# Two softmax reductions on VectorE: minimum and b2 in one operation with an accumulator output

## The chip, the cores and the metric

The kernel runs on the eight cores of one Trainium2 chip. Each core works by itself, without exchange: core 2b + h gives the 512 tokens of half h of sequence b. The metric is the device time of one execution on the slowest core, in microseconds. TensorE does matmuls (PE in the profile, its weight loads PEld), VectorE (DVE), ScalarE (ACT) and GpSimd (POOL) do the rest, and SyncE (SP) and ScalarE issue the transfers. The engines run their own lists of instructions and wait for one another on semaphores.

## The reference

An attention-like layer and a mixture of experts, both behind a normalization and with a residual sum. What the change touches is the first layer, for each of the four sequences of 1024 tokens with 128 features. The reference reshapes nothing here: T is the sequence that comes in.

```python
x = L0_attn_x                                    # (4, 1024, 128)
h = tanh(einsum('btd,ed->bte', layernorm(x), W1) + b1_)
s = einsum('bte,oe->bto', h, W2) + b2_           # one score per token
m = max(s, axis=1, keepdims=True)
e = exp(s - m)
num = cumsum(e * layernorm(x), axis=1)
den = cumsum(e, axis=1)
x = x + num / den
x = x + ffn(layernorm(x))                        # 16 experts, the best 8 gated, and a shared expert
```

A constant that is added to all scores of a sequence leaves e as it is, since m takes it too.

## The kernel before, in words

A core loads all eight 128-token tiles of its sequence (four pieces of two tiles, the own half last) and needs all eight scores, since the maximum goes over the whole sequence. The tokens are normalized (xn), turned by TensorE (ps_xnt), multiplied by W1 (ps_hid) and sent through tanh by ScalarE (hid). The score products (helper `score`, L653) use negated W2, so ps_score holds minus the score without b2: 128 partitions by eight tiles. The maximum of the scores is therefore a minimum here.

It is found in two steps, with TensorE between them. VectorE reduces the eight columns of each partition to one (low_row, L446). TensorE multiplies low_row, broadcast to 128 columns, by the identity (L676), so that every partition of ps_top holds the 128 values. VectorE reduces those to one (neg_top, L449) and makes the bias of the exponential from it (weight_bias, L451): neg_top minus b2 plus b2. ScalarE then forms the weights, exp(-ps_score + weight_bias) (L255).

From the weights on, VectorE multiplies xn by them (xw, L456) and sums them, TensorE makes the prefix of the other half (L682) and turns xw (L687), and scans over the tokens on VectorE give numerators (num_t, L481) and denominators. Then come the residual sum (att, L490), the second normalization (xf, L504), the gating, and the expert products (L741, L742, L745 with the weights split in a high and a low part, L810 to L814 for the way down), which make up the second half of the time.

Each engine's list is written out by hand in its own block, and nothing reorders it. On TensorE the helper `keep_warm` (L630) puts matmuls on constant data between the real ones: two between the scores and L676, and four (WARM_WEIGHT) between L676 and L682. GpSimd's subtractions for the low parts of the expert weights (L338) are held until xw is done; the casts for their high parts are on ScalarE behind the exponential (L263 to L267). Each operation of VectorE that reads what VectorE has just written waits for a semaphore first; neg_top_dve is the one between L449 and L451.

Of the kernel before, what the change touches and what calls it, by code (L numbers as in the profile page):

```python
# [7 lines left out]
P = 128  # L8
CORES = 8
OWN = B * T // CORES  # L10
TILES = OWN // P
# [26 lines left out]
def attention_moe_kernel(nc: bass.Bass, x, small, gate_w, pair_select, gate_up, down_w, out):  # L38
# [3 lines left out]
    ALU = mybir.AluOpType  # L42
    ACT = mybir.ActivationFunctionType
    AX = mybir.AxisListType

    ctx = ExitStack()
    with ctx:
        def sb(name, shape, dt=f32):
            return ctx.enter_context(nc.sbuf_tensor(name, shape, dt))

        def word(ap):
# [11 lines left out]
        b2_col = columns[:, B2:B2 + 1]  # L63
# [7 lines left out]
        weight_bias = sb("weight_bias", [P, 1])  # L71
# [26 lines left out]
        xnt = sb("xnt", [P, 2 * TILES * P])  # L98
        hid = sb("hid", [P, 2 * TILES * P])
        neg_score = sb("neg_score", [P, 2 * TILES])  # L100
        low_row = sb("low_row", [P, 1])
        neg_top = sb("neg_top", [P, 1])
        weight = sb("weight", [P, 2 * TILES])
        prefix = sb("prefix", [P, 1])
        before = sb("before", [P, TILES])
# [45 lines left out]
        ps_score = bank[0][:].rearrange("p (t r) -> p t r", t=2 * TILES)  # L151
        ps_top, ps_prefix, ps_den = bank[1], bank[2], bank[3]
# [11 lines left out]
        names = """w1_in columns_in gate_w_in select_in gu_in_a gu_in_b dn_in  # L164
            minus_half_set ones_set zeros_set warm_set pool_ones_set ident_set upto_set negated
            spread1_set stats1_set rstd1_set shift1_set xn_act xn_dve xnt_ps xnt_act xnt_dve hid_ps hid_set
            score_ps low_set top_ps neg_top_dve neg_top_set weight_set prefix_set sums_dve sums_set xw_set prefix_ps xwt_ps
            den_ps inv_den_set num_set num_ps att_set
            spread2_set stats2_set rstd2_set norm2_dve norm2_set half_inv_set xf_set xft_ps xft_hi_set xft_lo_set
            gw_dve gw_n2_set gw_inv_set gw_diag_set gwt_ps gwt_dve gwt_set select_set  # L170
# [4 lines left out]
        s = {n: ctx.enter_context(nc.semaphore(n)) for n in names}  # L175
# [200 lines left out]
        def _(dve):  # L376
# [64 lines left out]
            for k in range(2):  # L441
# [1 line left out]


            dve.wait_ge(s["score_ps"], 1)
            nc.vector.tensor_reduce(low_row[:], ps_score[:, :, 0], AX.X, ALU.min).then_inc(s["low_set"], 1)  # L446

            dve.wait_ge(s["top_ps"], 1)
            nc.vector.tensor_reduce(neg_top[:], ps_top[:, 0:P], AX.X, ALU.min).then_inc(s["neg_top_dve"], 1)  # L449
            dve.wait_ge(s["neg_top_dve"], 1)  # L450
            nc.vector.tensor_scalar(weight_bias[:], neg_top[:], b2_col, b2_col, ALU.subtract,  # L451
                                    ALU.add).then_inc(s["neg_top_set"], 1)
            dve.wait_ge(s["weight_set"], 1)
            for p in range(2):
                own = slice(TILES + p * PIECE_TILES, TILES + (p + 1) * PIECE_TILES)
# [458 lines left out]
```

## Time and profile before

| what | us |
|---|---|
| median of three timed runs | 47.85 (47.69 to 47.87) |
| the profiled execution | 47.49 |
| its span on the slowest core, core 3 | 45.5 |
| spans of all cores | 44.7 to 45.5 |
| VectorE busy in that span | 29.5 |
| ScalarE busy in that span | 22.3 |

The span goes from the first to the last instruction of the core; the time of an execution holds some 2 us more around it. Busy shares are averages over stages that have different limits, so the order of the waits in a stage says more than they do. The ends of matmuls are modelled, and neighbouring ones overlap in the rows.

### The profile page before, as it was taken

How to read it: one execution, taken by the hardware profiler on the slowest of the kernel's cores; microseconds unless marked ns; L12 is line 12 of the kernel's file. 1: busy time of each engine (PE TensorE's matmuls, PEld its weight loads, DVE VectorE, ACT ScalarE, POOL GpSimd, SP SyncE). 2: the span in 40 equal slices, each digit the busy share in tenths (PEclk: the TensorE clock that was granted, in tenths of full speed). 3: DMA queues.
4: the chain of work that ended last, by engine and by line, in shares of the span. 5: the costliest groups of instructions: out<-in, count | busy, mean ns of one | idle time of the engine just before them, and what ended most of it. 6: DMA issues, size and time to landing. Idle time of an engine off the chain costs nothing.

```text
span 45.5 us, 730 instructions; the slowest of 8 cores (44.7 to 45.5 us)
## 1 busy us (share of the span) xinstructions
PE 40.2 (88%) x229; PEld 30.6 (67%) x229; DVE 29.5 (65%) x102; ACT 22.3 (49%) x45; POOL 27.5 (61%) x36
## 2 busy tenths in 40 slices
PE   0999997998999899978999999999999999999400
PEld 0332364996739768718998788778888989899200
DVE  2309898940149899997349999899933955575300
ACT  0066407866019999224029389087805949143100
POOL 4963946094001996752920089999999999990000
PEclk9999999999999999999999999999999999999999
DMA  0199599997200000000000000000000000000060
GB/s 0 38 310 164 113 353 210 292 291 269 100 4 0 0 0 0 22 0 0 0 0 0 0 0 0 0 0 0 0 0 0 0 0 0 14 0 0 5 218 7
DMA packets 1667, 2.74 MB, mean 60 GB/s; under 512 B 336, under 2 KB 1248, under 8 KB 1664
## 3 DMA queue, kind: packets, MB, share of 16 engines
q1 hardware_dynamic: 1056, 2.29, 18.0%
q10 hardware_dynamic: 608, 0.40, 2.7%
q8 instruction: 2, 0.03, 0.3%
q14 instruction: 1, 0.01, 0.0%
HBM read 2.44 MB, written 0.26 MB: 59 GB/s over the span
## 4 chain that ended last, share of the span: by engine, by line
PE 76%; DVE 10%; ACT 3%; issue 2%; POOL 2%
PE bank L630 13%; PE bank L745 9%; PE bank L741 9%; PE bank L742 9%; PE bank L647 5%; PE bank L814 5%; PE bank L788 4%; PE bank L810 4%; PE bank L811 4%; PE bank L653 3%; PE bank L682 3%; DVE att L490 2%; DVE bn L384 2%; POOL rstd L350 2%; PE bank L639 1%
## 5 line engine op out<-in xcount | busy, mean ns | idle before, releaser
L630 PE MATMUL bank<-warm 128*128 128x512 bf16 x29 | 9.9, 478 | 1.1 <-DVE warm L378 1.1
L372 POOL TENSOR_TENSOR h_lo<-hfull,h_hi 128x512 fp32r<-128x512 f32 x7 | 8.9, 1298 | 0.1
L338 POOL TENSOR_TENSOR gu_lo<-gu,gu_hi 128x256 fp32r<-128x256 f32 (+1 forms) x9 | 6.1, 701 | 3.9 <-DVE xw L456 3.9
L741 PE MATMUL bank<-xft_hi,gu_hi 128*128 128x512 f32 (+1 forms) x20 | 7.4, 373 | 0.0
L742 PE MATMUL bank<-xft_hi,gu_lo 128*128 128x512 f32 (+1 forms) x20 | 7.1, 360 | 0.0
L745 PE MATMUL bank<-xft_lo,gu_hi 128*128 128x512 f32 (+1 forms) x20 | 7.0, 365 | 0.0
L630 PEld LDWEIGHTS bank<-warm 128*128 128x128 bf16 x29 | 3.4, 124 | 4.6 <-issue 3.0
L276 ACT ACTIVATE silu<-bank 128x512 f32<-128x512 f32 x8 | 4.8, 595 | 3.1 <-PE bank L745 3.0
L553 DVE TENSOR_TENSOR hfull<-prod,bank 128x512 f32<-128x512 f32 x7 | 4.7, 683 | 2.2 <-PE bank L788 2.2
L280 ACT CAST h_hi<-hfull 128x512 fp32r<-128x512 f32 x7 | 4.2, 618 | 2.0 <-DVE hfull L553 1.9
L548 DVE TENSOR_TENSOR prod<-silu,bank 128x512 f32<-128x512 f32 x7 | 4.8, 685 | 0.1
L360 POOL TENSOR_TENSOR dn_lo<-dn,dn_hi 128x640 fp32r<-128x640 f32 (+1 forms) x2 | 2.8, 1430 | 3.2 <-DVE comb_hl L593 3.2
L810 PE MATMUL bank<-h_hi,dn_hi 128*128 128x256 f32 x16 | 4.2, 280 | 0.0
L811 PE MATMUL bank<-h_hi,dn_lo 128*128 128x256 f32 x16 | 4.2, 280 | 0.0
L742 PEld LDWEIGHTS bank<-xft_hi,gu_lo 128*128 128x128 f32 x20 | 3.8, 188 | 0.5
L745 PEld LDWEIGHTS bank<-xft_lo,gu_hi 128*128 128x128 f32 x20 | 3.6, 189 | 0.6
L741 PEld LDWEIGHTS bank<-xft_hi,gu_hi 128*128 128x128 f32 x20 | 3.8, 188 | 0.4
L327 POOL TENSOR_TENSOR rstd<-var_eps,minus_half 128x2 f32<-128x2 f32 x4 | 2.8, 727 | 1.8 <-DVE var_eps L389 1.8
L814 PE MATMUL bank<-h_lo,dn_hi 128*128 128x256 f32 x16 | 3.6, 287 | 0.0
L810 PEld LDWEIGHTS bank<-h_hi,dn_hi 128*128 128x128 f32 x16 | 3.0, 188 | 0.1
L811 PEld LDWEIGHTS bank<-h_hi,dn_lo 128*128 128x128 f32 x16 | 3.0, 188 | 0.1
L788 PE MATMUL bank<-comb_t,select 128*128 128x512 f32 x8 | 3.1, 407 | 0.0
(122 smaller groups left out, 77.9 us busy)
## 6 DMA issues: line engine op xcount, KB each, us to landing
gu<-gate_up SPq DMA_DIRECT2D x1, 576.0 KB, 7.7
dn<-down_w SPq DMA_DIRECT2D x1, 576.0 KB, 8.6
gu<-gate_up SPq DMA_DIRECT2D x1, 512.0 KB, 5.0
xin<-x ACTq DMA_DIRECT2D x2, 128.0 KB, 3.1
xin<-x SPq DMA_DIRECT2D x2, 128.0 KB, 2.8
select_f<-pair_select SPq DMA_DIRECT2D x1, 128.0 KB, 8.5
out_t<-result_t ACTq DMA_DIRECT2D x1, 128.0 KB, 2.0
out_t<-result_t SPq DMA_DIRECT2D x1, 128.0 KB, 2.0
```

The source lines that it names most:

```text
L276: nc.scalar.activation(silu[c][:], ps_gate[c % 2][:], ACT.Silu).then_inc(s["silu_set"], 1)
L338: nc.gpsimd.tensor_tensor(gu_lo[:, cols], gu[:, cols], word(gu_hi[:, cols]), ALU.subtract).then_inc(s["gu_lo_set"], 1)
L372: nc.gpsimd.tensor_tensor(h_lo[c][:], hfull[c][:], word(h_hi[c][:]), ALU.subtract).then_inc(s["h_lo_pool"], 1)
L548: nc.vector.tensor_tensor(prod[c][:], silu[c][:], ps_up[c % 2][:], ALU.mult).then_inc(s["prod_set"], 1)
L630: mm(bank[free][:], warm[:], warm[:].unsqueeze(1).broadcast_to([P, TILES, P]), start=True, stop=True)
L741: mm(out_[:, tokens], gu_hi[:, cols], xft_hi[:, tokens], start=True, stop=False)
L742: mm(out_[:, tokens], gu_lo[:, cols], xft_hi[:, tokens], start=False, stop=False)
L745: return mm(out_[:, tokens], gu_hi[:, first:first + P], xft_lo[:, tokens], start=False, stop=True)
L788: mm(ps_comb[c % 2][:], select[:, tile(c)], comb_t[:], start=True, stop=True).then_inc(s["comb_ready"], 1)
L810: mm(ps_y[p][:, 0:PW], dn_hi[:, cols], h_hi[c][:, piece(p)], start=False, stop=False)
L811: mm(ps_y[p][:, 0:PW], dn_lo[:, cols], h_hi[c][:, piece(p)], start=False, stop=False)
L814: return mm(ps_y[p][:, 0:PW], dn_hi[:, c * D:(c + 1) * D], h_lo[c][:, piece(p)], start=False, stop=c == LAST)
```

## The change

Both reductions become an operation with a scalar and a minimum, whose accumulator output is the wanted column. The first subtracts b2 from the eight columns and takes the minimum into low_row. The second adds b2 to the 128 columns and takes the minimum straight into weight_bias. The elementwise results (low_all and bias_all) have to be written somewhere and are not read. The operation L451 and the semaphore neg_top_dve are gone; neg_top_set is now given by the second minimum.

```diff
@@ -98,8 +98,9 @@
         xnt = sb("xnt", [P, 2 * TILES * P])
         hid = sb("hid", [P, 2 * TILES * P])
         neg_score = sb("neg_score", [P, 2 * TILES])
+        low_all = sb("low_all", [P, 2 * TILES])
         low_row = sb("low_row", [P, 1])
-        neg_top = sb("neg_top", [P, 1])
+        bias_all = sb("bias_all", [P, P])
         weight = sb("weight", [P, 2 * TILES])
         prefix = sb("prefix", [P, 1])
         before = sb("before", [P, TILES])
@@ -164,7 +165,7 @@
         names = """w1_in columns_in gate_w_in select_in gu_in_a gu_in_b dn_in
             minus_half_set ones_set zeros_set warm_set pool_ones_set ident_set upto_set negated
             spread1_set stats1_set rstd1_set shift1_set xn_act xn_dve xnt_ps xnt_act xnt_dve hid_ps hid_set
-            score_ps low_set top_ps neg_top_dve neg_top_set weight_set prefix_set sums_dve sums_set xw_set prefix_ps xwt_ps
+            score_ps low_set top_ps neg_top_set weight_set prefix_set sums_dve sums_set xw_set prefix_ps xwt_ps
             den_ps inv_den_set num_set num_ps att_set
             spread2_set stats2_set rstd2_set norm2_dve norm2_set half_inv_set xf_set xft_ps xft_hi_set xft_lo_set
             gw_dve gw_n2_set gw_inv_set gw_diag_set gwt_ps gwt_dve gwt_set select_set
@@ -443,13 +444,12 @@
 
 
             dve.wait_ge(s["score_ps"], 1)
-            nc.vector.tensor_reduce(low_row[:], ps_score[:, :, 0], AX.X, ALU.min).then_inc(s["low_set"], 1)
+            nc.vector.tensor_scalar(low_all[:], ps_score[:, :, 0], b2_col, None, ALU.subtract, ALU.min,
+                                    accum_out=low_row[:]).then_inc(s["low_set"], 1)
 
             dve.wait_ge(s["top_ps"], 1)
-            nc.vector.tensor_reduce(neg_top[:], ps_top[:, 0:P], AX.X, ALU.min).then_inc(s["neg_top_dve"], 1)
-            dve.wait_ge(s["neg_top_dve"], 1)
-            nc.vector.tensor_scalar(weight_bias[:], neg_top[:], b2_col, b2_col, ALU.subtract,
-                                    ALU.add).then_inc(s["neg_top_set"], 1)
+            nc.vector.tensor_scalar(bias_all[:], ps_top[:, 0:P], b2_col, None, ALU.add, ALU.min,
+                                    accum_out=weight_bias[:]).then_inc(s["neg_top_set"], 1)
             dve.wait_ge(s["weight_set"], 1)
             for p in range(2):
                 own = slice(TILES + p * PIECE_TILES, TILES + (p + 1) * PIECE_TILES)
```

The order on VectorE around it, before. The casts are the last work before the scores arrive, xw is what waits for the weights:

```order
L442 CAST gu_hi<-gu 128x512 [waits gu_in_a]
L442 CAST gu_hi<-gu 128x512
L446 TENSOR_REDUCE low_row<-bank 128x1 [waits score_ps]
L449 TENSOR_REDUCE neg_top<-bank 128x1 [waits top_ps]
L451 TENSOR_SCALAR weight_bias<-neg_top,columns 128x1 [waits neg_top_dve]
L456 TENSOR_TENSOR xw<-xn,weight 128x256 [waits weight_set]
L456 TENSOR_TENSOR xw<-xn,weight 128x256
L461 TENSOR_SCALAR run_sum<-weight,columns 128x4
```

And in the changed kernel, the same place; low_all and bias_all are the results that nothing reads:

```order
L443 CAST gu_hi<-gu 128x512 [waits gu_in_a]
L443 CAST gu_hi<-gu 128x512
L447 TENSOR_SCALAR low_all,low_row<-bank,columns 128x8 [waits score_ps]
L451 TENSOR_SCALAR bias_all,weight_bias<-bank,columns 128x128 [waits top_ps]
L456 TENSOR_TENSOR xw<-xn,weight 128x256 [waits weight_set]
L456 TENSOR_TENSOR xw<-xn,weight 128x256
L461 TENSOR_SCALAR run_sum<-weight,columns 128x4
```

The row for the bias is gone with its wait, and both reductions are now operations with a scalar that have two outputs. What stands ahead of and behind them, and what they wait for from TensorE, is as before, and the lists of the other engines are the same.

## Rows read from the trace of the kernel before

**Rows 1.** The head of the page, its busy times, and three of its slice rows.
```profile
span 45.5 us, 730 instructions; the slowest of 8 cores (44.7 to 45.5 us)
...
PE 40.2 (88%) x229; PEld 30.6 (67%) x229; DVE 29.5 (65%) x102; ACT 22.3 (49%) x45; POOL 27.5 (61%) x36
...
PE   0999997998999899978999999999999999999400
...
PEclk9999999999999999999999999999999999999999
DMA  0199599997200000000000000000000000000060
```

**Rows 2.** Chain of waits, 11.3 to 16.2 us: start, length, engine, tile and line.
```profile
12.00 0.43 PE bank L630 x2
12.43 0.33 PE bank L676 x2
...
12.78 0.30 DVE neg_top L449
...
13.11 0.28 DVE weight_bias L451
...
13.41 0.28 ACT weight L255
...
13.74 1.16 PE bank L682 x8
```

**Rows 3.** Timeline of TensorE's matmuls and weight loads: start, length, then the instruction.
```profile
12.25 0.30 PEld L676 LDWEIGHTS bank<-ident,low_row 128*128 128x128 f32 x2 [0.32 <-DVE low_row L446]
12.27 0.48 PE L676 MATMUL bank<-ident,low_row 128*128 128x128 f32 x2
...
12.58 1.03 PE L630 MATMUL bank<-warm 128*128 128x512 bf16 x4
...
13.73 0.97 PEld L682 LDWEIGHTS bank<-weight,xn 128*128 128x128 f32 x8 [0.62 <-ACT weight L255]
```

**Rows 4.** Timeline of VectorE, 12.0 to 13.8 us.
```profile
12.04 0.17 DVE L446 TENSOR_REDUCE low_row<-bank 128x1 f32<-128x8 f32 x1 [2.44 <-PE bank L653]
13.72 0.76 DVE L456 TENSOR_TENSOR xw<-xn,weight 128x256 f32<-128x256 f32 x2 [0.34 <-ACT weight L255]
```

**Rows 5.** VectorE's groups by line and form, whole span: busy us, mean ns, idle before.
```profile
L490 DVE SCALAR_TENSOR_TENSOR att<-bank,inv_den,xin 128x128 f32<-128x128 f32 x4 | 1.3, 340 | 0.0
...
L456 DVE TENSOR_TENSOR xw<-xn,weight 128x256 f32<-128x256 f32 x2 | 0.8, 422 | 0.3 <-ACT weight L255 0.3
...
L481 DVE TENSOR_TENSOR_SCAN num_t<-zeros,prefix,bank 128x256 f32<-128x256 f32 x1 | 0.7, 747 | 0.0
...
L449 DVE TENSOR_REDUCE neg_top<-bank 128x1 f32<-128x128 f32 x1 | 0.3, 292 | 0.6 <-PE bank L676 0.6
...
L451 DVE TENSOR_SCALAR weight_bias<-neg_top,columns 128x1 f32<-128x1 f32 x1 | 0.3, 272 | 0.0
...
L467 DVE TENSOR_SCALAR prefix<-bank,columns 128x1 f32<-128x1 f32 x1 | 0.2, 218 | 0.1
...
L446 DVE TENSOR_REDUCE low_row<-bank 128x1 f32<-128x8 f32 x1 | 0.2, 165 | 2.4 <-PE bank L653 2.4
```

**Rows 6.** Timeline of GpSimd and ScalarE after the weights, up to 20.9 us.
```profile
18.30 0.70 POOL L350 TENSOR_TENSOR rstd<-var_eps,minus_half 128x2 f32<-128x2 f32 x1 [0.53 <-DVE var_eps L389]
...
20.18 0.37 ACT L272 CAST xft_hi<-bank 128x256 fp32r<-128x256 f32 x1 [1.74 <-PE bank L726]
```

**Rows 7.** Timeline of VectorE where operations follow each other without a wait.
```profile
19.30 0.34 DVE L504 TENSOR_SCALAR xf<-att,bn,rstd 128x128 f32<-128x128 f32 x1
19.56 0.17 DVE L526 RECIPROCAL inv_var<-var_eps 128x4 f32<-128x4 f32 x1
...
24.52 0.16 DVE L578 MATCH_REPLACE8 struck<-best,tanh_half 128x16 f32<-128x16 f32 x1
24.59 0.08 DVE L578 MATCH_VALUE_LOAD struck<-best,tanh_half 128x8 f32 x1
```

## The prediction

> **What bounds the kernel now.** I read the page's head first: the profiled execution has a span of 45.5 us on the slowest core, the cores lie within 0.8 us of each other, and the granted clock is 1.00 on all of them [rows 1]. TensorE is busy for 88% of that span [rows 1], but this is an average over stages, so the chain of waits comes next. In the stretch from 11.3 to 16.2 us, where the softmax weights are made, it is a relay and not TensorE at work: the last score products, two matmuls of L676, VectorE's minimum, VectorE's bias, ScalarE's exponential, and then the products of L682 [rows 2]. From the end of the scores at 12.00 us to the first product of L682 at 13.74 us there are 1.74 us in which no two links of the relay overlap.
>
> One link needs care. The chain puts 0.43 us from 12.00 us down to two warm matmuls of L630 ahead of L676 [rows 2], as if VectorE's first minimum cost nothing. The timeline of the weight loads says otherwise: L676's load starts at 12.25 us after 0.32 us of idleness that low_row ends, and L676's first matmul starts 0.02 us later [rows 3], as L682's does behind its own load on an idle engine (13.73 and 13.74 us) [rows 2, 3]. low_row itself runs from 12.04 us for 0.165 us, to 12.21 us [rows 4, 5]. So the warm matmuls and the minimum end together, and any time added to the minimum is on the path from its first nanosecond. Time taken away from it would have been hidden by the warm pair.
>
> Behind the stretch nothing stands still that would absorb a shift. VectorE's product xw and TensorE's L682 both start on the weights, at 13.72 and 13.74 us [rows 2, 4]. GpSimd's subtractions are held by xw and move with it, and it still waits 0.53 us for VectorE before its next work at 18.30 us [rows 6]. ScalarE's casts leave it 1.74 us of waiting for TensorE before L272 at 20.18 us [rows 6]. The DMA engines are quiet from the twelfth slice on (from 12.5 us) until the stores at the end [rows 1], so no load holds the casts. From the twentieth slice (21.6 us) to the thirty-seventh (42.1 us) TensorE is the bound, busy for nine tenths or more of each [rows 1], and it starts that stage on data which comes out of this relay. I count the shift of L682's start one to one for the end.
>
> **The change, part by part.** VectorE's order loses one row and exchanges two; the other engines keep theirs.
>
> First minimum. Before, it is a reduction of 128x8 in PSUM that takes 165 ns [rows 5]. After, it is an operation with a scalar read per partition, over the same 128x8. Such an operation is in the trace: L467, one column from PSUM with one scalar, takes 218 ns, 53 ns more than the reduction of eight columns without a scalar [rows 5]. Between 8 and 128 columns the two reductions differ by 127 ns [rows 5], 1.06 ns per column, so seven columns more than L467's could add up to 7 ns. I take 222 ns: +0.057 us, all on the path, as shown above.
>
> Second minimum. Before, the reduction starts at 12.78 us, the bias operation starts at 13.11 us [rows 2] and lasts 272 ns [rows 5], so bias is there at 13.38 us: 0.600 us in all. In it are 292 ns for the reduction, some 0.03 us until its semaphore lets the next start, and 272 ns for the bias with its two scalars on a single column [rows 5]. After, one operation reads 128x128 from PSUM with one scalar. The nearest row is L490, 128x128 from PSUM with one scalar and a second input, 340 ns [rows 5]; from the other side, the reduction's 292 ns plus 53 ns for the scalar gives 345 ns. I take 343 ns: 0.343 - 0.600 = -0.257 us. That bias_all is also written (128x128) costs nothing more by L490, which writes as much.
>
> Together -0.200 us, if the accumulator's value is there when the operation ends. That is the unknown of the case, because this trace has no operation with an accumulator output. I call X the time from the end of the main operation to the moment its accumulated value is released; it is paid twice, so the sum is -0.200 + 2X, and the break-even is X = 0.10 us.
>
> Bounds of X from rows. Below: 0, as for the reductions, whose result is released with their own end; also, the match-replace line L578 leaves two kinds of instruction in the trace for a single operation of the code, and a value load that starts at 24.59 us and takes 0.08 us ends with the replace in front of it (24.52 us and 0.16 us) [rows 7]. In the middle: a small operation behind a 128x128 one. L504 starts at 19.30 us and takes 0.34 us, the small L526 starts at 19.56 us, 0.08 us before that end, and ends at 19.73 us, 0.09 us after it [rows 7]. Above: a second instruction that starts only when the first is through, like the bias behind the reduction: 0.03 us plus 0.165 us for a small one gives 0.20 us, and with the slowest single-column operation of the trace, 272 ns [rows 5], 0.30 us. I take X = 0.08 us, near the small operation that follows without a wait and a little to the side of the value load, since nothing in the kernel puts a semaphore between an operation and its own accumulator. The sum is -0.200 + 0.160 = -0.040 us.
>
> The Trainium skill has a rule on this. "VectorE: DVE Perf Modes", section "Two Vector instructions with no wait between them", says that an operation which also writes out its accumulator is two instructions, the main one and a read of the accumulator. By that rule X is not 0, and the sum would lie at -0.04 us rather than at -0.20 us; no row here shows such a read.
>
> Profiled execution: 47.49 us with its span of 45.5 us [rows 1], so it becomes 47.45 us. That execution is 0.36 us under the median of the three timed runs, 47.85 us; the same step of -0.04 us from the median gives 47.81 us.
>
> What the second step could lose: it makes the bias 0.26 - X earlier relative to L676, and four warm matmuls stand between L676 and L682. They run from 12.58 us with a modelled end at 13.61 us [rows 3], 0.13 us before L682 starts [rows 2]. That end is not a wall: L676's first matmul starts at 12.27 us [rows 3] while the two warm ones in front of it have a modelled end at 12.43 us [rows 2], 0.16 us later. So L682 could follow L676 up to 0.13 + 0.16 = 0.29 us sooner than now, and the largest saving, 0.257 us, still fits.
>
> **The rivals.**
> (a) The accumulator comes for free, X near 0: -0.20 us, 47.65 us. For it: reductions deliver this way, and the order shows a single row. Against it: L578 shows that a single line can be two instructions.
> (b) The accumulator's read waits until the main operation is through. X is 0.20 us for a short read and 0.30 us for the slowest small operation, so the time is +0.20 to +0.40 us: 48.05 to 48.25 us. This is the one that ends slower; it decides from X = 0.22 us, where the sum passes +0.24 us. For it: the value of the last element must be in the accumulator before it can be read, and the bias behind the reduction waited that long. Against it: that pair had a semaphore between, and pairs without one overlap in rows 7. The rule of the skill that speaks for it is in the same page, section "The DRAIN you can't avoid": the next operation does not start until the pipe is empty. By that rule X would be 0.20 us or more; the trace does not agree for an ordinary pair, where L526 starts 0.08 us before L504 has ended.
> (c) The accumulation runs at the pace of the scan. The scan over 128x256 takes 747 ns where a product of 128x256 takes 422 ns [rows 5], 1.27 ns more per element. Over 128 and 8 elements that is +0.17 us, so the sum is +0.13 us and 47.98 us. Against it: the reduction accumulates too, at 1.06 ns per column, as worked out above.
> (d) Nothing arrives at the end: some wait later swallows the shift, 47.85 us. The rows named above leave little place for it.
>
> **How the numbers follow.** 0.5% of 47.85 us is 0.24 us, about what can be told from no change here. I give the forecast (X between 0.04 and 0.12 us) 0.60, (a) 0.10, (b) 0.18, (c) 0.07, (d) 0.05. The predicted time is 47.81 us. The timed runs scatter from 47.69 to 47.87 us, so cases near the bound spill over it. Faster by over 0.5%: about a third of (a) and a twentieth of the forecast, and a little of (d), 0.08. Slower by over 0.5%: rather more than half of (b), a fourth of (c), and a twentieth of the forecast, 0.15. The rest, 0.77, is within 0.5%. The range reaches from 47.57 us, (a) less half the scatter, to 48.15 us, the middle of (b).
>
> **What would show it.** In the changed profile, the first operation should take 220 to 225 ns and the second 340 to 350 ns; each may have a second row on the same line, and its end against the main one's end is X. From the end of the scores to L676's load I expect 0.25 + 0.057 + 0.08 = 0.39 us instead of 0.25 us. From VectorE's start on ps_top to ScalarE's exponential I expect 0.343 + 0.08 + 0.03 = 0.45 us instead of 0.63 us. The relay from 12.00 us to L682 should be 1.70 us instead of 1.74 us. An X above 0.2 us, a main operation above 400 ns, or an unchanged relay with a changed end would prove the working wrong.

## The result, and the profile after

| | before | changed |
|---|---|---|
| median of twenty timed runs each, us | 47.78 | 47.57 |
| lowest and highest, us | 47.50 to 48.19 | 47.27 to 47.77 |
| ratio, 95% interval | | 0.9952 (0.9934 to 0.9970) |
| profiled execution, us | 47.49 | 47.72 |
| its span on the slowest core, us | 45.5 (core 3) | 45.7 (core 1) |
| relay, VectorE's start on the scores to L682's weight load, us, over the cores | 1.69 or 1.70 | 1.52 or 1.53 |

The change makes the kernel faster by 0.48%, 0.21 us between the medians. The forecast was 47.81 us, no change that can be told, and it missed: with twenty runs the interval leaves no change out, and the median stands on the lower end of the range, 47.57 us. The size itself lies just inside the 0.5% that the prediction took for what can be told.

The first thing to see is that the two profiled executions point the other way. The one after is 0.23 us longer than the one before. The end of a core is made of four parts (the front up to VectorE's start on the scores, the relay, the stretch from L682's load to the last copy on VectorE, and the store), so the timeline is read part by part. VectorE's lines of the changed kernel, on its slowest core (start, length, instruction), with the load and the exponential that they release:

```profile
12.74 0.23 DVE L447 TENSOR_SCALAR_CACHE_REDUCE low_all<-bank,columns 128x8 f32<-128x8 f32 x1 [2.08 <-PE bank L653]
12.89 0.09 DVE L447 DVE_READ_ACCUMULATOR low_all<-bank,columns 128x1 f32 x1
13.03 0.30 PEld L676 LDWEIGHTS bank<-ident,low_row 128*128 128x128 f32 x2 [0.39 <-DVE low_all L447]
...
13.36 1.03 PE L630 MATMUL bank<-warm 128*128 128x512 bf16 x4
13.56 0.35 DVE L451 TENSOR_SCALAR_CACHE_REDUCE bias_all<-bank,columns 128x128 f32<-128x128 f32 x1 [0.58 <-PE bank L676]
13.84 0.08 DVE L451 DVE_READ_ACCUMULATOR bias_all<-bank,columns 128x1 f32 x1
13.95 0.27 ACT L256 ACTIVATE weight<-bank,weight_bias 128x8 f32<-128x8 f32 x1 [1.77 <-DVE bias_all L451]
...
14.27 0.97 PEld L682 LDWEIGHTS bank<-weight,xn 128*128 128x128 f32 x8 [0.38 <-ACT weight L256]
...
43.12 0.42 DVE L621 COPY result_t<-bank 128x256 f32<-128x256 f32 x1 [1.00 <-PE bank L814]
```

The same groups by line, with the mean in ns behind the busy time:

```profile
L451 DVE TENSOR_SCALAR_CACHE_REDUCE bias_all<-bank,columns 128x128 f32<-128x128 f32 x1 | 0.4, 352 | 0.6 <-PE bank L676 0.6
L447 DVE TENSOR_SCALAR_CACHE_REDUCE low_all<-bank,columns 128x8 f32<-128x8 f32 x1 | 0.2, 226 | 2.1 <-PE bank L653 2.1
L447 DVE DVE_READ_ACCUMULATOR low_all<-bank,columns 128x1 f32 x1 | 0.1, 85 | 0.0
L451 DVE DVE_READ_ACCUMULATOR bias_all<-bank,columns 128x1 f32 x1 | 0.1, 83 | 0.0
```

Each line has become two instructions, the main one and a read of the accumulator. The read is 83 to 85 ns long, but it begins before the main instruction is through and ends with it: 12.89 + 0.09 = 12.98 us against 12.74 + 0.23 = 12.97 us, and 13.84 + 0.08 = 13.92 us against 13.56 + 0.35 = 13.91 us. X of the prediction is 0.01 us. What waits for the value agrees: L676's load starts 13.03 - 12.97 = 0.06 us behind the main instruction, where it started 12.25 - 12.21 = 0.04 us behind the plain reduction on core 3 [rows 3, 4], and 0.05 to 0.07 us behind it on the others.

So the parts stand like this. From VectorE's start on the scores to L676's load it was 12.25 - 12.04 = 0.21 us [rows 3, 4] and is 13.03 - 12.74 = 0.29 us, 0.08 us more. From the start on ps_top to the exponential it was 13.41 - 12.78 = 0.63 us [rows 2] and is 13.95 - 13.56 = 0.39 us, 0.24 us less. These are single cores, read to 0.01 us; the whole relay is 0.16 to 0.18 us shorter on every core, 1.69 or 1.70 us before and 1.52 or 1.53 us after.

The other parts explain why the profiled execution is longer all the same. The front is one: VectorE comes to the scores between 11.56 and 12.14 us on the cores of the execution before, between 11.65 and 12.74 us on those after, and core 1, the latest, is the one that is shown. Its chain of waits begins with a transfer:

```profile
1.21 4.71 DMA xin<-x
5.94 0.43 DVE bn L385
```

The stretch from L682's load to the last copy on VectorE is the same in both kernels, 43.12 - 14.27 = 28.85 us here and 28.85 to 28.90 us on all sixteen cores of both executions. The way from the end of that copy to the core's end, with the last store, is between 2.1 and 2.5 us in both kernels: before, core 0 has its copy at 42.18 us and a span of 44.7 us, core 3 at 42.61 us and 45.5 us, which is 0.3 to 0.4 us more behind the copy. Front and store differ from one execution to the next by more than the whole effect. One execution of each can't show it (the changed kernel, profiled once more, took 47.45 us, 0.04 us less than before); the medians and the relay can.

Medians and ratios leave out executions in which one die ran slower or that took over 1.5% more than the fastest of their kernel, so the first four experiments, on a chip where cores of one die ran at a clock of 0.97, give only the durations in their traces, on core 5 (clock 0.998 or 1.000), and in the later timings 18 of 29 executions of the kernel before count; seven of the eleven left out took 48.00 to 48.33 us with every core's clock at 0.99 or above, which draws the base of those ratios down.

### The profile page after: what moved, and what is told of

The parts are those of the page before. It is cut to its first block, busy times and chain, and to the rows that moved or that the text cites. A ratio compares the mean times of both kernels' runs of the same rounds, so it can differ in the third digit from the quotient of the medians.

```text
span 45.7 us, 731 instructions; the slowest of 8 cores (44.6 to 45.7 us)
## 1 busy us (share of the span) xinstructions
PE 39.8 (87%) x229; PEld 30.2 (66%) x229; DVE 29.2 (64%) x103; ACT 22.5 (49%) x45; POOL 27.5 (60%) x36
## 4 chain that ended last, share of the span: by engine, by line
PE 67%; DMA 10%; DVE 10%; issue 2%; ACT 2%; POOL 2%; SPq 1%
DMA xin<-x 10%; PE bank L745 9%; PE bank L741 9%; PE bank L742 9%; PE bank L647 5%; PE bank L814 4%; PE bank L788 4%; PE bank L810 4%; PE bank L811 4%; PE bank L653 3%; DVE bn L385 3%; PE bank L630 3%; PE bank L639 3%; DVE att L490 2%; PE bank L682 2%
## 5 line engine op out<-in xcount | busy, mean ns | idle before, releaser
L630 PE MATMUL bank<-warm 128*128 128x512 bf16 x29 | 9.0, 437 | 1.1 <-DVE warm L379 1.1
L385 DVE BATCH_NORM_STATS2 bn<-xin 128x6 f32<-128x256 f32 x4 | 1.7, 429 | 3.3 <-DMA xin<-x 3.3
```

The source lines that it names most:

```text
L630: mm(bank[free][:], warm[:], warm[:].unsqueeze(1).broadcast_to([P, TILES, P]), start=True, stop=True)
```

## Experiments

### One edit alone: the first minimum

```diff
-            nc.vector.tensor_reduce(low_row[:], ps_score[:, :, 0], AX.X, ALU.min).then_inc(s["low_set"], 1)
+            nc.vector.tensor_scalar(low_all[:], ps_score[:, :, 0], b2_col, None, ALU.subtract, ALU.min,
+                                    accum_out=low_row[:]).then_inc(s["low_set"], 1)
```

The rest is the kernel before.

> Only the first minimum has the accumulator output; the second is the reduction with its bias operation as before (b2 is then subtracted once more than added, a constant that numerator and denominator share). Theory: each edit acts alone and on the path, and the accumulator's read ends about 0.01 us behind its main operation, so the first minimum is 0.07 us longer than the reduction's 0.165 us and the relay from the scores' end to L682 is 1.74 + 0.07 = 1.81 us; time +0.07 us, ratio 1.001 to 1.002. Rival: the warm pair in front of L676 covers the first minimum (the chain of before put that stretch down to it), so the relay stays at 1.74 us. Rival: the first edit gives a gain of its own, below 1.74 us.

Measured on core 5:

```profile
12.07 0.23 DVE L447 TENSOR_SCALAR_CACHE_REDUCE low_all<-bank,columns 128x8 f32<-128x8 f32 x1 [2.50 <-PE bank L655]
12.23 0.08 DVE L447 DVE_READ_ACCUMULATOR low_all<-bank,columns 128x1 f32 x1
...
12.89 0.29 DVE L451 TENSOR_REDUCE neg_top<-bank 128x1 f32<-128x128 f32 x1 [0.58 <-PE bank L678]
13.22 0.27 DVE L453 TENSOR_SCALAR weight_bias<-neg_top,columns 128x1 f32<-128x1 f32 x1
13.52 0.27 ACT L256 ACTIVATE weight<-bank,weight_bias 128x8 f32<-128x8 f32 x1 [2.01 <-DVE weight_bias L453]
...
42.62 0.42 DVE L623 COPY result_t<-bank 128x256 f32<-128x256 f32 x1 [0.91 <-PE bank L816]
```

From 12.07 us to the exponential it is 1.45 us, where the kernel before has 1.38 us on core 5 (1.37 us on core 3, from 12.04 us to 13.41 us [rows 2, 4]). The relay is 1.76 or 1.77 us on all cores, 0.06 to 0.08 us over before. The edit by itself makes the relay longer, and the warm pair ahead of L676 covers none of it. That confirms the reading of rows 3 against the chain, which had put this stretch down to the warm matmuls [rows 2]. The expectation counted the relay from the scores' end, 0.04 us ahead of VectorE's start, so 1.81 us there is 1.77 us here.

That the 0.07 us reach the end of the core is not shown. From L682's load to the last copy it is 28.76 to 28.78 us on cores 4 to 7, all at a clock of 1.00, where the other kernels have 28.80 to 28.91 us at that clock. So from VectorE's start on the scores to the last copy core 5 takes 42.62 - 12.07 = 30.55 us, and 42.12 - 11.56 = 30.56 us in the kernel before: here the end shows nothing of the loss. The last ten matmuls start 0.113 us apart, where they do 0.118 us apart in the kernel before and 0.117 us in the changed one, on the same core; why is open.

### One edit alone: the second minimum

```diff
-            nc.vector.tensor_scalar(low_all[:], ps_score[:, :, 0], b2_col, None, ALU.subtract, ALU.min,
-                                    accum_out=low_row[:]).then_inc(s["low_set"], 1)
+            nc.vector.tensor_reduce(low_row[:], ps_score[:, :, 0], AX.X, ALU.min).then_inc(s["low_set"], 1)
```

against the changed kernel.

> Only the second minimum has the accumulator output; the first is the reduction as before (b2 is added once without having been subtracted, a constant that numerator and denominator share). Theory: one operation with its read takes 0.36 us in place of 0.60 us, so the relay is 1.74 - 0.24 = 1.50 us, 0.07 us shorter than in the changed kernel, and the time 0.24 us below before, ratio 0.995. Rival, warm matmuls in front of L682 as a wall: their first one starts 0.07 us earlier than in the changed kernel too, so a wall would show as a relay above 1.50 us with L682's weight load starting later than 0.05 us after the weights.

Measured on core 5:

```profile
12.05 0.17 DVE L447 TENSOR_REDUCE low_row<-bank 128x1 f32<-128x8 f32 x1 [1.13 <-PE bank L652]
...
12.80 0.35 DVE L450 TENSOR_SCALAR_CACHE_REDUCE bias_all<-bank,columns 128x128 f32<-128x128 f32 x1 [0.58 <-PE bank L675]
13.08 0.08 DVE L450 DVE_READ_ACCUMULATOR bias_all<-bank,columns 128x1 f32 x1
13.20 0.27 ACT L256 ACTIVATE weight<-bank,weight_bias 128x8 f32<-128x8 f32 x1 [1.70 <-DVE bias_all L450]
...
13.52 0.97 PEld L681 LDWEIGHTS bank<-weight,xn 128*128 128x128 f32 x8 [0.38 <-ACT weight L256]
```

The relay is 13.52 - 12.05 = 1.47 us (1.45 to 1.47 us over the cores), 0.23 to 0.25 us under before. The two edits add up: +0.07 and -0.24 give the -0.17 us of the change. The load starts 0.05 us after the exponential's end at 13.47 us, so no warm matmul holds it.

### What costs: the scalar or the accumulator

```diff
-            nc.vector.tensor_scalar(low_all[:], ps_score[:, :, 0], b2_col, None, ALU.subtract, ALU.min,
+            nc.vector.tensor_scalar(low_all[:], ps_score[:, :, 0], 0.0, None, ALU.subtract, ALU.min,
...
-            nc.vector.tensor_scalar(bias_all[:], ps_top[:, 0:P], b2_col, None, ALU.add, ALU.min,
+            nc.vector.tensor_scalar(bias_all[:], ps_top[:, 0:P], 0.0, None, ALU.add, ALU.min,
```

> The changed kernel with the constant 0.0 in place of the b2 column in both operations (b2 is left out, which cancels). Theory: the scalar read per partition costs about 0.055 us of each operation, and the rest of the excess over a reduction is the accumulator's read. So the main operations take 0.175 and 0.295 us, the reads end 0.01 us behind them, the relay is 1.57 - 0.11 = 1.46 us and the time 0.11 us under the changed kernel's. Rival: the excess belongs to the accumulating form itself; the operations stay at 0.23 and 0.35 us and the relay at 1.57 us.

The groups by line on core 5:

```profile
L451 DVE TENSOR_SCALAR_CACHE_REDUCE bias_all<-bank 128x128 f32<-128x128 f32 x1 | 0.3, 292 | 0.6 <-PE bank L676 0.6
L447 DVE TENSOR_SCALAR_CACHE_REDUCE low_all<-bank 128x8 f32<-128x8 f32 x1 | 0.2, 167 | 2.5 <-PE bank L653 2.5
L447 DVE DVE_READ_ACCUMULATOR low_all<-bank 128x1 f32 x1 | 0.1, 84 | 0.0
L451 DVE DVE_READ_ACCUMULATOR bias_all<-bank 128x1 f32 x1 | 0.1, 84 | 0.0
```

With a constant the two operations take 167 and 292 ns, what the plain reductions of the same shapes take, 165 and 292 ns [rows 5]. The whole excess of the changed kernel's operations, 226 - 167 = 59 ns and 352 - 292 = 60 ns, is the scalar that is read per partition. The accumulating main instruction itself costs nothing that can be read here. Its 84 ns read is a row of its own, and what it adds is seen against the plain reductions below. The relay is 1.40 or 1.41 us, 0.12 us shorter than in the changed kernel, 0.01 us from the 0.11 us that were expected.

### Both minima as plain reductions

b2 is left out, since a constant in all scores cancels between numerator and denominator.

```diff
-            nc.vector.tensor_scalar(low_all[:], ps_score[:, :, 0], b2_col, None, ALU.subtract, ALU.min,
-                                    accum_out=low_row[:]).then_inc(s["low_set"], 1)
+            nc.vector.tensor_reduce(low_row[:], ps_score[:, :, 0], AX.X, ALU.min).then_inc(s["low_set"], 1)
...
-            nc.vector.tensor_scalar(bias_all[:], ps_top[:, 0:P], b2_col, None, ALU.add, ALU.min,
-                                    accum_out=weight_bias[:]).then_inc(s["neg_top_set"], 1)
+            nc.vector.tensor_reduce(weight_bias[:], ps_top[:, 0:P], AX.X, ALU.min).then_inc(s["neg_top_set"], 1)
```

It was run twice, the first time for its trace:

> Both minima are plain reductions and b2 is not used at all, since a constant in all scores cancels; the second reduction writes weight_bias itself. Theory: the gain of the change is the bias operation and its wait that went, and the scalars and accumulators cost about 0.06 and 0.01 us each. So the first takes 0.165 us, the second 0.292 us in place of 0.60 us, the relay is 1.74 - 0.31 = 1.43 us and the time 0.31 us below before, ratio 0.9935, against 0.9952 of the change. Rival: the warm matmuls before L682 hold it (they start 1.16 us before L682 in before and need 0.86 us at one per 0.21 us), then the relay does not go below 1.45 us or so and the weight load sits ready. Rival: what is gained in the relay is not seen at the end; the ratio is then that of the change.

Measured on core 5:

```profile
12.10 0.17 DVE L447 TENSOR_REDUCE low_row<-bank 128x1 f32<-128x8 f32 x1 [1.38 <-PE bank L651]
...
12.65 1.03 PE L628 MATMUL bank<-warm 128*128 128x512 bf16 x4
12.85 0.29 DVE L450 TENSOR_REDUCE weight_bias<-bank 128x1 f32<-128x128 f32 x1 [0.58 <-PE bank L674]
13.18 0.27 ACT L256 ACTIVATE weight<-bank,weight_bias 128x8 f32<-128x8 f32 x1 [1.63 <-DVE weight_bias L450]
...
13.50 0.97 PEld L680 LDWEIGHTS bank<-weight,xn 128*128 128x128 f32 x8 [0.32 <-ACT weight L256]
```

The relay is 1.40 us (1.39 or 1.40 us on all cores), 0.30 us under before and 0.13 us under the changed kernel. It is also only 0.01 us under the version with constants (1.40 or 1.41 us), so the two accumulator reads together cost some 0.01 us. The load again follows the exponential by 0.05 us, though the warm matmuls' modelled end lies at 13.68 us, behind it. The expectation's 1.43 us is 1.39 us in this count.

Timed beside the changed kernel on one chip:

> Both minima as plain reductions without b2, which cancels; timed once more. Theory: the relay is 1.40 us, 0.30 us under before, and this arrives at the end: ratio 0.9935 to 0.994. Rival: the end takes only what the changed kernel got, ratio 0.996.

> The changed kernel again, beside the plain minima on one chip. Theory: the relay from VectorE's start on the scores to the weight load of L682 is 1.53 us against 1.70 us of before, and the time 0.17 to 0.21 us under before, ratio 0.996. Rival: the gain at the end was larger than the relay because something later gained too; then the stretch from that start to the last instruction shrinks by more than 0.17 us.

| | before | changed | plain minima |
|---|---|---|---|
| timed runs that count | 18 | 12 | 12 |
| median, us | 47.72 | 47.59 | 47.50 |
| mean, us | 47.71 | 47.69 | 47.52 |
| ratio to before, 95% interval | | 1.0003 (0.9966 to 1.0040) | 0.9967 (0.9931 to 1.0002) |
| relay, us, over the cores | 1.69 or 1.70 | 1.52 or 1.53 | 1.39 or 1.40 |

The relays came out as expected on all cores. The times are too coarse to say more: the runs of the kernel before spread over 0.7 us here, the interval of the changed kernel reaches from 0.34% faster to 0.4% slower, and it shows no gain by itself. Its median is lower than the ratio suggests, because three of its twelve runs took 47.94 to 48.08 us and draw the mean up. It overlaps with the first measurement, 0.9934 to 0.9970, which has more runs and a narrower interval. The medians stand in the order of the relays, but that plain reductions beat the change at the end is likely and not shown. The rival that something later gained as well, since the medians of the first measurement differ by 0.21 us and the relays by 0.17 us, finds nothing in the traces: from VectorE's start on the scores to the last copy it is 30.54 to 30.60 us before and 30.38 to 30.42 us in this changed run, 0.16 us less between the means.

### Does a shift arrive at the end

Four copies of the one bias column delay it in the changed kernel; the lines that declare the columns and the semaphore are left out here.

```diff
+                                    accum_out=delayed[0][:]).then_inc(s["delay_set"], 1)
+            for i in range(4):
+                dve.wait_ge(s["delay_set"], i + 1)
+                target = weight_bias if i == 3 else delayed[i + 1]
+                nc.vector.tensor_copy(target[:], delayed[i][:]).then_inc(s["neg_top_set" if i == 3 else "delay_set"], 1)
```

> The changed kernel with four copies of the one bias column behind the second minimum, each waiting for the one before. Theory: a copy costs 0.16 us and 0.04 us until the next starts, so the relay is 1.53 + 0.80 = 2.33 us, and the shift arrives one to one: 0.80 us over the changed kernel, 0.6 us over before, ratio 1.013. Rival: later waits swallow part of a shift, then less than 0.80 us arrives at the end (a half would give ratio 1.004).

On core 5, where the copies run from 13.17 to 13.88 us:

```profile
13.05 0.08 DVE L452 DVE_READ_ACCUMULATOR bias_all<-bank,columns 128x1 f32 x1
13.17 0.53 DVE L457 COPY delayed<-delayed 128x1 f32<-128x1 f32 x3
13.73 0.15 DVE L457 COPY weight_bias<-delayed 128x1 f32<-128x1 f32 x1
13.92 0.27 ACT L257 ACTIVATE weight<-bank,weight_bias 128x8 f32<-128x8 f32 x1 [2.52 <-DVE weight_bias L457]
```

A copy with its wait costs 0.187 us, not 0.20 us, and the relay is 2.27 or 2.28 us, 0.75 us over the changed kernel. From L682's load to the last copy it is 28.80 to 28.85 us on the eight cores, 0 to 0.1 us under what it is before and in the changed kernel: the shift reaches the last copy nearly whole. The ratio is 1.0113 (1.0061 to 1.0165). The relay is 0.57 us over before, which would be a ratio of 1.012. The medians say 48.17 - 47.59 = 0.58 us over the changed kernel where 0.75 us was due; with the spread of the store and the front that difference stays open. The rival, half of the shift swallowed, would have given a ratio of 1.004, which the interval leaves out.

### Do the warm matmuls hold L682

The chain of the changed kernel's profile suggests it:

```profile
13.13 0.39 PE bank L676 x2
13.52 0.86 PE bank L630 x4
14.38 1.05 PE bank L682 x8
```

It has neither VectorE nor ScalarE between L676 and L682, only the four warm matmuls, while the timeline has L682's load waiting 0.38 us for the weights. One of the four was taken out of the plain version:

```diff
-WARM_START, WARM_TOP, WARM_WEIGHT, WARM_DEN, WARM_NUM, WARM_ATT, WARM_NORM = 14, 2, 4, 2, 1, 2, 2
+WARM_START, WARM_TOP, WARM_WEIGHT, WARM_DEN, WARM_NUM, WARM_ATT, WARM_NORM = 14, 2, 3, 2, 1, 2, 2
```

> The plain minima with three warm matmuls in place of four between L676 and L682. Theory: the weights and not the warm matmuls release L682, so the relay stays 1.40 us and the time that of the plain minima, ratio 0.994. Rival: the fourth warm matmul, which by its spacing of 0.21 us is through about when the weights are, holds the first product by some hundredths of a us; then the relay or the products behind it are shorter. Rival against: the longer pause lets the granted clock fall, seen as a clock below 1.00 in the stretch behind it.

Measured on core 5:

```profile
12.46 0.81 PE L628 MATMUL bank<-warm 128*128 128x512 bf16 x3
...
12.98 0.27 ACT L256 ACTIVATE weight<-bank,weight_bias 128x8 f32<-128x8 f32 x1 [1.63 <-DVE weight_bias L450]
...
13.30 0.97 PEld L680 LDWEIGHTS bank<-weight,xn 128*128 128x128 f32 x8 [0.53 <-ACT weight L256]
```

The relay stays 1.39 us on every core, and the stretch behind it is 28.87 to 28.90 us on cores 0 to 5, as in the other kernels. The idle time before the load grows from 0.32 to 0.53 us. The warm matmuls before L682 hold nothing; that the chain names them because their modelled end comes last is a reading of the rows. Ratio 0.9974 (0.9935 to 1.0012), not to be told from the plain version. The rival of the clock stays open. In this profile cores 6 and 7 had a mean clock of 0.99, with a dip late in the span, far behind the pause (0.89 to 0.91 between 33 and 39 us on core 6), and 29.28 and 29.26 us behind the relay. Among the timed runs, five of twelve had a core below 0.99, against two of thirteen of the plain version and four of twenty-nine of the kernel before, which is too few to decide.

## Why the prediction was wrong

The step that failed is X, the time until the accumulated value is released, set at 0.08 us and paid twice. It measured 0.01 us, which moves the sum from -0.04 to -0.18 us, and the relay came to -0.17 us. The cause is shown at the length of the relay by the edits taken singly and the constants; that it arrives at the end rests on the twenty runs and the unchanged stretch behind it. The rest of the sum held: the first operation was put at 222 ns and took 226 ns, the second at 343 ns and took 352 ns, and the stretch that they replaced was 0.600 us.

X was set by the wrong rows. The step took the pair of an ordinary operation and a small one behind it (L504 and L526 [rows 7]), where the small one ends 0.09 us after the first. The accumulator's read starts as early as that small operation does, 0.08 us before the end in front of it (12.89 against 12.97 us). But the small operation is 0.17 us long. The read is 0.084 us long, as the value load of the match-replace line, 0.08 us, which ends with the operation in front of it [rows 7]. That row was in the prediction, as the lower end. A rival held the right value: (a), X near 0, -0.20 us, was given a tenth, and the argument against it (that one line can leave two instructions) was true and did not bear on the time.

The Trainium skill, "VectorE: DVE Perf Modes", section "Two Vector instructions with no wait between them", says that there are two instructions; the trace agrees, with DVE_READ_ACCUMULATOR under both lines. The prediction's inference from it, that X is then not 0, did not follow: the number of instructions is not the time on the path. Rival (b) would have the read start at 12.97 us or later, and it started at 12.89 us. The rule that spoke for it is in the Trainium skill, "VectorE: DVE Perf Modes", section "The DRAIN you can't avoid": the next operation does not start until the pipe empties. The prediction took it without the end of that paragraph, by which a next operation that is not held starts earlier, and with this the trace agrees. Rival (c), the scan's pace, falls with 292 ns for 128 columns with a constant.

The other steps. That time added to the first minimum is on the path from its first nanosecond was right for the relay, shown by the edit alone (+0.07 us). That time taken away from it would have been hidden by the warm pair was not tried, and it does not fit what the prediction says further on: L676's first matmul starts 0.16 us before that pair's modelled end, so this end is not a wall. That the warm matmuls before L682 are no wall was right, shown by taking one away. That the shift arrives one to one was right within the scatter of the timed runs: the part behind the relay is 28.85 to 28.90 us with and without the change, and a delay of 0.57 us over before gave 1.13% where 1.2% was due. Rival (d) falls with it. One to one holds to about 0.1 us and no finer, since that part came down to 28.80 us with the delay and to 28.76 us with the first edit alone.

The base shifted the comparison as well. The prediction started from the median of three runs, 47.85 us, and over twenty runs the kernel before has 47.78 us. Of the 0.24 us between forecast and result, 0.07 us are this, 0.13 us are the relay, and 0.04 us lie within what these runs can tell. The 0.5% taken as the bound of what can be told was also too wide for a comparison of twenty runs each, whose interval is 0.18% to either side; the working should have asked for the sign of a change of 0.2 us too. The range has a slip as well: (a) less half the scatter is 47.65 - 0.09 = 47.56 us, not 47.57 us, and the result lies that close to it.

## What to carry to other kernels

Price an operation by its scalar inputs too: the scalar per partition cost 0.06 us in both operations, as much as 56 columns at 1.05 ns, while the accumulator output cost 0.01 us at most. Look for constants that cancel in a softmax: here the small operation and its semaphore, both without effect on the result, were worth 1.70 - 1.40 = 0.30 us, and the change kept 0.12 us of it as two scalars that cancel as well. When an effect is as small as 0.2 us, read it as the length of a relay between two fixed marks on every core, since a single profiled execution moved the other way by as much. Then read the stretch behind the relay as well, which gave back the 0.07 us of the first edit.

## What the runs showed of the hardware

On VectorE an elementwise operation with a minimum and an accumulator output appears as TENSOR_SCALAR_CACHE_REDUCE and DVE_READ_ACCUMULATOR. The read is 81 to 85 ns long on the cores and runs read, starts 0.15 us after an operation on 8 columns and 0.28 us after one on 128 (with a scalar), and ends within 0.01 us of the main one. The form runs at (352 - 226) / 120 = 1.05 ns per column, as the reductions do at (292 - 165) / 120 = 1.06 ns. I had expected the read to be late by about its own length. The spread of the ends was also unexpected: 0.3 us between cores of one execution behind the same last copy, in both kernels, whose cause is open.
